# One transformer decoder layer in float32: the two halves of the sorted expert layer made on other engines, with three small moves in the order of the work

## The diff under test

- Sorted layer: ScalarE writes relu twice, once rounded to float32r into `h1h`, once in place in PSUM; VectorE subtracts `h1h` from the PSUM bank. The tile `r1` and GpSimd's copy are gone. TensorE reuses a gate bank when VectorE has read it (`hl`), where before it was when ScalarE had (`r`).
- GpSimd makes all four halves of the weights, in order of the blocks; `W1l` comes from VectorE. VectorE gets `yT` (down product plus bias) from ScalarE.
- Attention, front: `kvlo` of group 2 one step earlier on VectorE; TensorE's `output(0)` after the scores of step 6, and three filler matmuls ahead of `ranks`.
- Last sublayer: statistics and the preparation behind them one or two slots later.

```diff
@@ -74,7 +74,7 @@
 SM_SCALE = 1.0 / math.sqrt(DK + DR)
 HUGE = 1e30
 
-LAG1, NB1, RB1, WB, XB, BB = 4, 6, 4, 3, 3, 6
+LAG1, NB1, WB, XB, BB = 4, 6, 3, 3, 6
 
 LAG2, RB2, CB2, TB2 = 3, 4, 11, 6
 BEHIND, EARLY = 8, 5
@@ -83,8 +83,8 @@
 NBG = NP2 // BG
 
 
-SLOTS = dict(cmbA=-5, cmbB=-4, paggr=-3, prstd=-2, pnb=-1, pxn=0, pxT_ps=2, pxT=2, fxl=3, lg=4, lgS=4, back=5, sc=6, rt_a=7,
-             rt_b=8, rt_c=9, rt_d=10, c_ps=15, cT=15, accS=11, tp=12, x2=13)
+SLOTS = dict(cmbA=-3, cmbB=-3, paggr=-2, prstd=-2, pnb=0, pxn=1, pxT_ps=3, pxT=3, fxl=4, lg=5, lgS=5, back=6, sc=7, rt_a=8,
+             rt_b=9, rt_c=10, rt_d=11, c_ps=15, cT=15, accS=11, tp=12, x2=13)
 
 
 FIRST = dict(cmbA=4, cmbB=4, paggr=4, pnb=5, pxn=6, pxT_ps=8, pxT=8, fxl=9, lg=10, lgS=10, back=11, sc=11, rt_a=12, rt_b=13,
@@ -252,7 +252,6 @@
             W1h, W1l, W2h, W2l = (a(n, [P, 2, F1], F32R) for n in ("W1h", "W1l", "W2h", "W2l"))
             xg = a("xg", [P, XB, TPS, D])
             xh, xl = (a(n, [P, 2, ST], F32R) for n in ("xh", "xl"))
-            r1 = a("r1", [P, RB1, ST])
             h1h, h1l = (a(n, [P, NB1, ST], F32R) for n in ("h1h", "h1l"))
             yT = a("yT", [P, 2, ST])
             ysb = a("ysb", [P, 2, TPS, D])
@@ -325,7 +324,7 @@
             "xn xo xT xh xl kv_ps kvs kvh kv cq_ps cq k_ps kst v_ps vh s_ps max sm exp sum rden p pv pT_ps ph "
             "u_ps uh o_ps x1 bst mva eps rstd xs").split()}
         B = {n: sem("f1_" + n) for n in (
-            "xT_ps xh xl up r hh hl dn yT yt_ps ysb w1h w1l w2h w2l").split()}
+            "xT_ps xh xl up r hl dn yT yt_ps ysb w1h w1l w2h w2l").split()}
         F = {n: sem("f2_" + n) for n in (
             "up gate act rc t dn accS tp x2 cmb1 cmb bst pstat prstd pnb pxn pxT_ps fxh xT fxl lg lgS back sc cw c_ps cT "
             "chain pxv").split()}
@@ -608,24 +607,21 @@
                 pool.tensor_tensor(W2l[:, b % 2, :], wraw[:, b % WB, 1, :], W2h[:, b % 2, :].bitcast(F32),
                                    ALU.subtract).then_inc(B["w2l"], 1)
 
-            w_high(0, 0)
-            w_high(1, 0)
-            w_high(0, 1)
-            w2_low(0)
-            w_high(1, 1)
-            for n in range(NCB):
-                b, c = n // FB, n % FB
-                if c == 0 and b >= 2:
-                    w_high(b, 1)
-                if c == 1 and 2 <= b + 1 < NBK:
-                    w_high(b + 1, 0)
-                if c == 2 and b >= 1:
-                    w2_low(b)
-                pool.wait_ge(B["r"], n + 1)
-                if n >= NB1:
-                    pool.wait_ge(B["dn"], n - NB1 + 1)
-                pool.tensor_scalar(h1h[:, n % NB1, :], r1[:, n % RB1, :], 1.0, 0.0, ALU.mult, ALU.add)\
-                    .then_inc(B["hh"], 1)
+            def w1_low(b):
+                pool.wait_ge(B["w1h"], b + 1)
+                pool.tensor_tensor(W1l[:, b % 2, :], wraw[:, b % WB, 0, :], W1h[:, b % 2, :].bitcast(F32),
+                                   ALU.subtract).then_inc(B["w1l"], 1)
+
+            for b in range(2):
+                w_high(b, 0)
+                w1_low(b)
+                w_high(b, 1)
+                w2_low(b)
+            for b in range(2, NBK):
+                w_high(b, 0)
+                w1_low(b)
+                w_high(b, 1)
+                w2_low(b)
 
 
             pool.wait_ge(s_y[0], 16 * ((NBK + 1) // 2))
@@ -830,13 +826,6 @@
                     act.wait_ge(B["up"], FB * (b - 1))
                 copy(xh[:, b % 2, :], bank[6][:, :]).then_inc(B["xh"], 1)
 
-            def y_out(b):
-                act.wait_ge(B["dn"], FB * (b + 1))
-                if b >= 2:
-                    act.wait_ge(B["yt_ps"], b - 1)
-                act.activation(yT[:, b % 2, :], bank[2 + b % 2][:, :], ACT.Identity, bias=bcur[:, b % BB, FB:FB + 1])\
-                    .then_inc(B["yT"], 1)
-
             def y_tokens(b):
                 act.wait_ge(B["yt_ps"], b + 1)
                 if b >= 2:
@@ -848,8 +837,6 @@
                 b, c = n // FB, n % FB
                 if c == 2 and b + 1 < NBK:
                     sorted_high(b + 1)
-                if c == 0 and 0 <= b - 2 < NBK:
-                    y_out(b - 2)
                 if c == 2 and 0 <= b - 2 < NBK:
                     y_tokens(b - 2)
                 if n >= NCB:
@@ -857,10 +844,11 @@
                 if c == 0:
                     act.wait_ge(s_w[b % WB], 48 * (b // WB + 1))
                 act.wait_ge(B["up"], n + 1)
-                if n >= RB1:
-                    act.wait_ge(B["hl"], n - RB1 + 1)
-                act.activation(r1[:, n % RB1, :], gate_bank1(n)[:, :], ACT.Relu, bias=bcur[:, b % BB, c:c + 1])\
-                    .then_inc(B["r"], 1)
+                if n >= NB1:
+                    act.wait_ge(B["dn"], n - NB1 + 1)
+                bias = bcur[:, b % BB, c:c + 1]
+                act.activation(h1h[:, n % NB1, :], gate_bank1(n)[:, :], ACT.Relu, bias=bias)
+                act.activation(gate_bank1(n)[:, :], gate_bank1(n)[:, :], ACT.Relu, bias=bias).then_inc(B["r"], 1)
 
 
             def normalise(j):
@@ -1187,8 +1175,11 @@
                         ts(at, at, EPS, None, ALU.add).then_inc(A["eps"], 1)
                 if 0 <= n < NT:
                     maximum(n)
-                for step in head_steps(n, ("xl", "kvlo")):
-                    head(*step)
+                for name, j, part in head_steps(n, ("xl", "kvlo")):
+                    if name != "kvlo" or j != 2:
+                        head(name, j, part)
+                if n == 3:
+                    head("kvlo", 2, 0)
                 if n in CTX["copy"]:
                     context(CTX["copy"].index(n))
                 statistics_rest(n)
@@ -1201,22 +1192,23 @@
                 dve.wait_ge(B["xh"], b + 1)
                 tt(xl[:, b % 2, :], bank[6][:, :], xh[:, b % 2, :].bitcast(F32), ALU.subtract).then_inc(B["xl"], 1)
 
-            def w1_low(b):
-                dve.wait_ge(B["w1h"], b + 1)
-                tt(W1l[:, b % 2, :], wraw[:, b % WB, 0, :], W1h[:, b % 2, :].bitcast(F32), ALU.subtract)\
-                    .then_inc(B["w1l"], 1)
-
-            w1_low(0)
-            w1_low(1)
+            def y_out(b):
+                dve.wait_ge(B["dn"], FB * (b + 1))
+                if b >= 2:
+                    dve.wait_ge(B["yt_ps"], b - 1)
+                ts(yT[:, b % 2, :], bank[2 + b % 2][:, :], bcur[:, b % BB, FB:FB + 1], None, ALU.add).then_inc(B["yT"], 1)
+
             sorted_low(0)
-            for n in range(NCB):
+            for n in range(NCB + LAG1 + 1):
                 b, c = n // FB, n % FB
-                if c == 1 and 2 <= b + 1 < NBK:
-                    w1_low(b + 1)
+                if c == 0 and 0 <= b - 2 < NBK:
+                    y_out(b - 2)
+                if n >= NCB:
+                    continue
                 if c == 2 and b + 1 < NBK:
                     sorted_low(b + 1)
-                dve.wait_ge(B["hh"], n + 1)
-                tt(h1l[:, n % NB1, :], r1[:, n % RB1, :], h1h[:, n % NB1, :].bitcast(F32), ALU.subtract)\
+                dve.wait_ge(B["r"], n + 1)
+                tt(h1l[:, n % NB1, :], gate_bank1(n)[:, :], h1h[:, n % NB1, :].bitcast(F32), ALU.subtract)\
                     .then_inc(B["hl"], 1)
 
 
@@ -1604,7 +1596,7 @@
                 ins.then_inc(A["s_ps"], 1)
 
             for n in range(-LEAD, NT + TAIL):
-                if 0 <= n - LAG["out"] < NT:
+                if 0 <= n - LAG["out"] < NT and n != 6:
                     output(n - LAG["out"])
                 if 0 <= n - LAG["pT"] < NT:
                     transposed_p(n - LAG["pT"])
@@ -1614,6 +1606,8 @@
                     values(n - LAG["u"])
                 if 0 <= n < NT:
                     score(n)
+                if n == 6:
+                    output(n - LAG["out"])
                 if n in CTX["product"]:
                     logits1(CTX["product"].index(n))
                 if n in CTX["back"]:
@@ -1629,6 +1623,7 @@
                 if n == 3:
                     out_bias()
                 if n == 5:
+                    unread(bank[0], 3)
                     ranks()
             pe.wait_ge(A["x1"], NT)
             for m in range(NT - 6, NT):
@@ -1651,7 +1646,7 @@
                     pe.wait_ge(B["xl"], b + 1)
                     pe.wait_ge(B["w1l"], b + 1)
                 if n >= 4:
-                    pe.wait_ge(B["r"], n - 3)
+                    pe.wait_ge(B["hl"], n - 3)
                 at = slice(c * P, (c + 1) * P)
                 three(gate_bank1(n)[:, :], W1h[:, b % 2, at], W1l[:, b % 2, at], xh[:, b % 2, :], xl[:, b % 2, :])\
                     .then_inc(B["up"], 1)
```

## The program it belongs to

```python
x = x + attention(layernorm(x))                 # 8 heads, low-rank q and kv (32), rotary part 32, full softmax over 64
x = x + experts1(layernorm(x), ctx)             # router on ctx: top 2 of 8 experts, softmax of the two
x = x + experts2(layernorm(x))                  # 32 experts of width 64, group-limited top 8, silu(gate) * up, shared expert

# experts1, the sublayer that the change is about
h = relu(einsum('bsd,edf->bsef', x, W1) + b1)   # 128 -> 512
y = einsum('bsef,efd->bsed', h, W2) + b2        # 512 -> 128
out = einsum('bsed,bse->bsd', y, combine)
```

## Where the time went without the edit

| | |
|---|---|
| time, median of 3 runs | 740.51 us (740.22 to 749.05) |
| profiled execution: time, span | 741.62 us, 739.9 us |
| TensorE matmul (PE) busy | 664.8 us, 90% |
| VectorE (DVE) busy | 540.9 us, 73% |
| ScalarE (ACT) busy | 346.0 us, 47% |
| GpSimd (POOL) busy | 399.6 us, 54% |
| sorted layer, first to last `h1h` copy | 207.6 to 363.3 us |

### Its profile

How to read it: one execution, slowest core, us unless ns; L and a number is a source line. 1 busy time by engine, 2 the same in 40 slices (tenths; PEclk the granted TensorE clock), 3 DMA queues, 4 the chain that set the end, 5 groups by cost and what they waited for, 6 DMA issues and landing times. The chain is left out here.

```text
span 739.9 us, 11113 instructions
## 1 busy us (share of the span) xinstructions
PE 664.8 (90%) x3460; PEld 470.9 (64%) x3460; DVE 540.9 (73%) x1262; ACT 346.0 (47%) x630; POOL 399.6 (54%) x487
## 2 busy tenths in 40 slices
PE   8878888885889999999986799989898998999997
PEld 8545555554877777777764566656565665666663
DVE  4796888898269999999665397758485765858573
ACT  3756777643056666666633534343343434353221
POOL 6135787787869999999574664442607153000000
PEclk9988999989799999999997999999999999999999
DMA  9910210001134665763110834534435363444561
GB/s 231 326 59 1 78 67 30 29 36 41 61 122 131 197 196 176 200 188 124 56 45 16 192 92 110 151 96 126 121 96 132 115 157 80 123 103 114 131 164 35
DMA packets 74872, 84.14 MB, mean 114 GB/s; under 512 B 15345, under 2 KB 43995, under 8 KB 74814
## 3 DMA queue, kind: packets, MB, share of 16 engines
q1 hardware_dynamic: 69688, 74.93, 36.5%
q0 software_dynamic: 4288, 8.40, 3.8%
q10 hardware_dynamic: 838, 0.11, 0.1%
HBM read 64.48 MB, written 18.87 MB: 113 GB/s over the span
## 5 line engine op out<-in xcount | busy, mean ns | idle before, releaser
L917 ACT ACTIVATE r_s<-bank 128x512 f32<-128x512 f32 x136 | 80.7, 598 | 153.2 <-PE bank L1498 151.5
L1726 PE MATMUL pair_banks<-t_s,Dn 128*128 128x512 f32 x272 | 138.8, 598 | 0.0
L1219 DVE TENSOR_TENSOR h1l<-r,h1h 128x512 fp32r<-128x512 f32 x92 | 111.5, 1230 | 16.4 <-POOL h1h L627 16.4
L1324 DVE TENSOR_TENSOR rc_s<-r_s,score_banks 128x512 f32<-128x512 f32 x90 | 61.6, 685 | 69.2 <-ACT r_s L917 54.8
L1496 PE MATMUL bank<-fxh,Gh 128*128 128x512 f32 x136 | 94.4, 694 | 0.0
L1337 DVE TENSOR_TENSOR t_s<-rc_s,bcb 128x512 f32<-128x512 f32 x128 | 88.5, 694 | 1.4 <-PE pair_banks L1726 0.8
L627 POOL TENSOR_SCALAR h1h<-r 128x512 fp32r<-128x512 f32 x92 | 74.3, 812 | 16.5 <-ACT r L862 14.2
L554 POOL DMA_INDIRECT x_sorted<-xsb,posi x64 | 63.6, 993 | 25.9 <-issue 13.5
L638 POOL DMA_INDIRECT yg<-y_sorted,posi x64 | 63.0, 984 | 24.9 <-issue 18.4
L646 POOL TENSOR_TENSOR mvp<-mvp,meps 128x4 f32<-128x4 f32 x8 | 1.6, 202 | 121.6 <-DVE mvp L1247 121.2
L1726 PEld LDWEIGHTS pair_banks<-t_s,Dn 128*128 128x128 f32 x272 | 51.8, 191 | 15.9 <-issue 5.3
(11 more groups left out here) (312 smaller groups left out, 1628.1 us busy)
## 6 DMA issues: line engine op xcount, KB each, us to landing
bcb<-c_rows SPq DMA_DIRECT2D x128, 256.0 KB
wraw<-in_L_xattn_W SPq DMA_DIRECT2D x46, 256.0 KB
x_sorted<-wraw SPq DMA_DIRECT2D x1, 5888.0 KB, 17.5
xg<-x_sorted SPq DMA_DIRECT2D x23, 256.0 KB, 3.5
y_sorted<-ysb SPq DMA_DIRECT2D x23, 256.0 KB, 3.0
ctxb<-in_ctx SPq DMA_DIRECT2D x8, 256.0 KB, 5.7
out<-x_all SPq DMA_DIRECT2D x8, 256.0 KB
x_all<-in_x SPq DMA_DIRECT2D x2, 512.0 KB, 5.0
```

Source lines behind the costliest of these rows:

```text
L917: act.activation(r_s[:, n % RB2, :], bank[n % 3][:, :], ACT.Silu).then_inc(F["act"], 1)
L1219: tt(h1l[:, n % NB1, :], r1[:, n % RB1, :], h1h[:, n % NB1, :].bitcast(F32), ALU.subtract)\
L1324: tt(rc_s[:, n % CB2, :], r_s[:, n % RB2, :], bank[3 + n % 3][:, :], ALU.mult).then_inc(F["rc"], 1)
L1726: mm(bank[6][:, :], Dn[:, weights_of(p), :], t_s[:, n % TB2, :], start=(p == 0), stop=(p == NC2 - 1))\
```

## On the chip

The kernel now needs 2.5% less time.

The kernel after takes 723.13 us (median of 10 runs, 721.41 to 728.11), the kernel before beside it 741.87 us (median of 10): the ratio is 0.9747, 95% interval 0.9714 to 0.9781, or 18.8 us less.

The account below looks back on a forecast made before the run. The prediction took TensorE to set the sorted layer's pace and VectorE the attention's. It summed 740.5 - 6 (sorted layer) - 4 (front) = 730.5 us, nothing for the later statistics, and predicted 731 us, 8 in 10 between 723 and 739.

Parts of the forecast that it names:

- two terms: Sorted layer, 6 us less from shorter waits for `xl`; last sublayer's later statistics, nothing, give or take 2 us.
- the third: Attention front: shorter waits for `kvS` and `pa`, mostly kept, 4 us less.
- The sorted layer's term: Sorted layer: 6 of the 8.5 us that TensorE waits for `xl` come back.
- the 2.6 us per 60 in which TensorE stands: Sorted layer: TensorE, busy 57.4 of 60 us, sets the pace; only its idle 2.6 us can be won.
- The last sublayer: Later statistics shift whole chains by one slot without shortening them: counted as nothing, give or take 2 us.
- The front: Attention front: the new order shortens waits for `kvS` and `pa`; VectorE then sets the pace, so 4 us less.
- the 4.9 that the forecast counted on: Attention front: TensorE's one wait for `kvS` of 3.7 us and one of 1.2 us for `pa`, to be shortened.
- The bounds for ScalarE and GpSimd: Sorted layer, per block of 6.83 us: ScalarE's added passes at most 6.9 us, GpSimd's weights about 5.0; both should fit.
- The strongest way to a slower kernel: Sorted layer: ScalarE or GpSimd late, TensorE waits 0.5 us in 23 blocks, front's gain lost: about 752 us; over 2% slower 0.03.

## Afterwards

### Why the forecast had the direction right and two sizes wrong

The forecast was 731 us, in a range of 723 to 739, with 0.83 on a change within 2% and 0.14 on more; 723.13 us was measured, 2.5% less than before, the less likely side of the 2% and the very edge of the range. That it still fell inside is in part luck: two terms came out larger than forecast, by 6.7 and 4.2 us, and the third by 2.3 us smaller.

**The main cause.** The sorted layer became 12.7 us shorter (154.0 to 141.3 us from the first to the last product with `W2h`), because TensorE no longer waits once a block for `xl`, the low half of the next block's input (8.5 us of idle time in 23 waits before, 1.2 in 2 after). The change's part for the sorted layer, alone, gave the same 141.3 us. `xl` had been late because the rounding copy of the hidden layer ran on GpSimd: with that copy on ScalarE, but the subtraction still out of SBUF and the low half of W1 still on VectorE, the layer again took 141.3 us. So neither the read from PSUM nor the move of the weights' half is needed for the gain. What the copy did to `xl` was not taken apart. It put a step of 0.8 us behind GpSimd's other work into the chain; with it VectorE's subtractions took 1230 ns in the mean, against 776 without it; and it held `W2l`, the low half of W2, beside the subtraction that `xl` stood behind. In one block VectorE waited 0.52 us for the copy, and its three instructions ahead of `xl` took 1.09, 1.09 and 1.78 us, where 0.69 is the median of each without the copy: by this estimate 1.9 us too much, for 0.49 us that TensorE lost. Either may have been enough.

The Trainium skill ("SBUF — State Buffer", section "SBUF: two separate sides") says that a VectorE instruction with two inputs in SBUF and a GpSimd instruction that reads SBUF exclude each other on a shared port for a whole instruction. The traces agree: beside the same four weight operations on GpSimd the subtraction took 691 to 695 ns with one operand in PSUM and 680 to 1450 ns with both in SBUF, and GpSimd's `W2l` 1.30 and 1.75 us. Before, with the copy on GpSimd as well, the subtraction took 677 to 1787 ns.

**The sorted layer's term was too small: 6 us were forecast, 12.7 came.** The step that failed was to take idle time for the price of the wait: the forecast held that only the 2.6 us per 60 in which TensorE stands could be won. A matmul is recorded with 0.39 us while they follow each other at 0.23, so a busy TensorE need not be one at its pace. Where the profile shows 0.33 us of idle time, the next matmul came 0.49 us late, and the block took 6.96 us in place of 6.33. In the kernel after with `xl` put one place later on VectorE, 20.0 us more of idle time showed and the layer grew by 25.0. The better reading was the rate: 281 matmuls in 60 us before, 303 after. The Trainium skill ("Perfetto Trace Analysis", section "Identifying the Most-Contended Engine") says that the busy share of matmuls is a poor measure for the headroom of TensorE, and names the busy share of weight loads as one of two to use. The traces agree: in the layer matmuls were busy 146.7 of 154 us before (95%), weight loads 116.3 (75%), and after 118.2 of 142 (83%).

**The last sublayer was counted as nothing, give or take 2 us, and gave 4.2 us (1.7 to 6.7).** The forecast was that the whole chain of the next slice's preparation shifts by a slot and leaves its waits alone. The diff does not shift it as a whole: its first step moves by two slots, `prstd` by none, the steps from `pnb` to `rt_d` by one. The later slots alone gave a ratio of 0.9944 (0.991 to 0.9977). The wait for `fxl`, the low half of the next slice's input, went from 2.0 to 2.2 us in each of four slices to 0.6 to 1.8, and one slice of the four had the dip to the 1.2 GHz level that followed a wait, where before two had it. The shorter waits go with a shorter stand of ScalarE ahead of the high half, 1.4 and 2.5 us in two slices against 3.7 to 3.8; which of the moved steps did it was not tried and stays open.

**The front was sized too large, or at least not confirmed.** 4 us were forecast; the new order alone gave 1.7 us (from 0.4 us more to 3.9 us less time). In the traces the first scatter into the sorted order comes 2.6 us earlier in the mean. TensorE's wait of 1.2 us for `pa` is gone, but its waits for `kvS`, whose low half VectorE makes, only fell from 4.7 to 2.4 us: 3.5 us of the 4.9 that the forecast counted on.

**The bounds for ScalarE and GpSimd held.** The strongest way to a slower kernel was that one of them would need more than a block. ScalarE, with two passes a chunk, is busy 129.0 of 142 us in the layer, about 5.8 us a block of 6.34 where up to 6.9 was feared. GpSimd needs 3.8 us, not 5.0: its operations are shorter with VectorE's operand in PSUM (`W2l` 1.30 us, against 1.70 before and 1.75 with the operand back in SBUF). Neither holds TensorE up, which is busy in all of 60 us in the middle of the layer.

Measured each by itself, the sorted layer's part, the front's and the last sublayer's add up to 9.5 + 1.7 + 4.2 = 15.4 us, against 18.8 us together; their intervals cover the difference.

### What to carry to other kernels

Read a TensorE-heavy stage by its rate of matmuls against the spacing of undisturbed ones, not by its busy share; here a wait that showed 0.33 us cost 0.6. An engine that does not set the pace can still delay it through a neighbour: with a copy moved from GpSimd to ScalarE, VectorE's subtractions took 776 ns in place of 1230, with their operands where they were. And a preparation moved by a slot or two is not free of consequence where its end is waited for in nearly every slice.

### What the runs showed of the hardware that was not expected

- Behind a wait of TensorE that shows 0.33 us, the spacing to the predecessor is 0.72 us instead of 0.23, and the next spacing 0.33.
- ScalarE's relu from PSUM back into PSUM in place takes 657 to 679 ns in the mean, no more than into SBUF (693 to 702 ns).
- After a wait of 2.16 us TensorE's granted clock fell to 0.50 for a 2 us window; after one of 2.19 us in another slice of the same run it stayed at 1.00.
